# A graph network's second edge sweep written out without a loop, and one elementwise product cut into four

### What does this kernel compute?

```python
def _L1_gnn_ref(node_feats, edge_feats, chi_scalar, cutoffs, senders, receivers, ...):
    def _mlp(x, w0, b0, w1, b1):
        return jax.nn.silu(x @ w0 + b0) @ w1 + b1
    w_ij = _mlp(edge_feats, rad_w0, rad_b0, rad_w1, rad_b1)
    w_ij = w_ij + _mlp(chi_scalar, sph_w0, sph_b0, sph_w1, sph_b1)
    w_ij = w_ij.reshape(-1, H, HD)                      # H, HD = 8, 16
    q = (node_feats @ wq).reshape(-1, H, HD)[receivers]
    k = (node_feats @ wk).reshape(-1, H, HD)[senders]
    alpha = (q * w_ij * k).sum(axis=-1) / jnp.sqrt(jnp.float32(HD))
    alpha = alpha * cutoffs[:, None]
    v = (node_feats @ wv).reshape(-1, H, HD)[senders]
    out = jax.ops.segment_sum(alpha[..., None] * v, receivers, num_segments=n_nodes) / AVG_NUM_NEIGHBORS
    return out.reshape(n_nodes, D)
```

### What was edited?

On every engine the 51 steps of the second sweep are written out; the 11-turn loop inside the pass is gone, so that step numbers are constants but for the pass. And where the group's weights are the stored ones, VectorE's product with them is four instructions of 128 columns in place of one of 512; only the last signals.

```diff
-UNROLL2, LAST2 = 4, 4
...
-        def steps2(eng, step, p):
-            run_steps(eng, UNITS, step, p, UNROLL2, LAST2)
+        def steps2(step, p):
+
+            for c in range(UNITS):
+                step(Step(c, p=p, total=UNITS))
...
             with sp.Fori(0, n_pass2) as p:
-                steps2(sp, sweep2, p)
+                steps2(sweep2, p)
...
             with pool.Fori(0, n_pass2) as p:
-                steps2(pool, sweep2, p)
+                steps2(sweep2, p)
...
             with act.Fori(0, n_pass2) as p:
-                steps2(act, sweep2, p)
+                steps2(sweep2, p)
...
             with pe.Fori(0, n_pass2) as p:
-                steps2(pe, sweep2, p)
+                steps2(sweep2, p)
...
                 dve.wait_ge(s_qk, g.tick + 1)
                 if m is None:
                     dve.wait_ge(s_wload[s.slot(2)], (s.round(2) + 1) * 16)
-                    w = w_sb[:, s.slot(2), :]
-                else:
-                    dve.wait_ge(mlp2.s_w, m.tick + 1)
-                    w = w2_ps[m.slot(2)][:, :]
-                dve.tensor_tensor(prod[:, j, :], prod[:, j, :], w, ALU.mult).then_inc(s_qkw, 1)
+                    for t in range(TILES):
+                        own = slice(t * D, (t + 1) * D)
+                        last = dve.tensor_tensor(prod[:, j, own], prod[:, j, own], w_sb[:, s.slot(2), own], ALU.mult)
+                    last.then_inc(s_qkw, 1)
+                    return
+                dve.wait_ge(mlp2.s_w, m.tick + 1)
+                dve.tensor_tensor(prod[:, j, :], prod[:, j, :], w2_ps[m.slot(2)][:, :], ALU.mult).then_inc(s_qkw, 1)
...
             with dve.Fori(0, n_pass2) as p:
                 start_pass2(p)
-                steps2(dve, sweep2, p)
+                steps2(sweep2, p)
```

### Where does the old version spend its time?

How to read it: one execution, slowest core, us unless ns; L and a number is a source line. 1 busy time by engine, 2 the same in 40 slices (tenths; PEclk the granted TensorE clock), 3 DMA queues, 4 the chain that set the end, 5 groups by cost and what they waited for, 6 DMA issues and landing times.

```text
span 1676.1 us, 43517 instructions
## 1 busy us (share of the span) xinstructions
PE 1538.9 (92%) x12636; PEld 1429.3 (85%) x12636; DVE 1361.1 (81%) x3812; ACT 954.0 (57%) x1411; POOL 1217.6 (73%) x1202
## 2 busy tenths in 40 slices
PE   4499999999999869999999999999999999999995
PEld 3378988889898749998989898989898989898995
DVE  8997879788786548887888787888887888888886
ACT  3354656656465455665656565655565656565664
POOL 5777777777777257777777777777777777777771
PEclk9999999999999879999999999999999999999998
DMA  4133333343333376666666666666666666666663
GB/s 123 51 109 102 115 104 115 104 120 111 102 114 89 93 223 176 187 183 181 179 180 186 176 186 181 185 179 182 181 185 176 184 176 186 175 185 176 187 187 107
DMA packets 176755, 257.32 MB, mean 154 GB/s; under 512 B 80278, under 2 KB 91213, under 8 KB 176476
## 3 DMA queue, kind: packets, MB, share of 16 engines
q0 software_dynamic: 50240, 129.44, 27.7%
q1 hardware_dynamic: 123100, 124.61, 25.5%
q10 hardware_dynamic: 3264, 1.64, 0.3%
HBM read 232.76 MB, written 22.79 MB: 152 GB/s over the span
## 4 chain that ended last, share of the span: by engine, by line
PE 69%; POOL 11%; issue 7%; DVE 4%; DMA 3%; ACT 2%; DVEq 1%; SPq 0%; POOLq 0%; ACTq 0%
PE bank L1095 35%; PE bank L1103 13%; POOL arena L804 11%; PE bank L1077 9%; PE bank L1079 4%; PE bank L1134 3%; PE bank L1241 3%; PE bank L1125 1%; DMA arena<-xs_d,idx 1%; DMA idx<-in_src_e 1%; DVE xsplit L1472 1%; DVE late L1719 1%; ACT nodes L960 0%; DVE red L1736 0%; DVE late L1757 0%
## 5 line engine op out<-in xcount | busy, mean ns | idle before, releaser
L792 POOL DMA_INDIRECT arena<-kv_d,idx x808 | 800.7, 991 | 282.6 <-issue 271.9
L1095 PEld LDWEIGHTS bank<-w,hid 128*128 128x128 f32 x6464 | 783.2, 193 | 28.7 <-issue 3.5
L1095 PE MATMUL bank<-w,hid 128*128 128x128 f32 x6464 | 792.4, 276 | 1.7 <-ACT bank L892 1.7
L908 ACT ACTIVATE hid<-bank,b 128x512 f32<-128x512 f32 x808 | 500.4, 683 | 266.2 <-PE bank L1079 254.1
L804 POOL DMA_INDIRECT arena<-xs_d,idx x358 | 355.7, 993 | 114.4 <-issue 109.6
L1077 PE MATMUL bank<-xsplit,w_hi 128*128 128x512 f32 x808 | 347.1, 440 | 19.7 <-DVE xsplit L1472 19.6
L1472 DVE TENSOR_TENSOR xsplit<-xraw,xsplit 64x256 fp32r<-64x256 f32 x808 | 287.7, 413 | 8.6 <-ACT xsplit L900 2.3
L1103 PE MATMUL bank<-onehot,late 128*128 128x126 f32 x1616 | 220.9, 286 | 33.6 <-DVE late L1757 31.3
L1103 PEld LDWEIGHTS bank<-onehot,late 128*128 128x128 f32 x1616 | 198.2, 197 | 37.7 <-DVE late L1757 35.4
L892 ACT ACTIVATE bank<-b_full 128x512 f32<-128x512 f32 x199 | 119.2, 599 | 163.4 <-DVE late L1757 161.8
L900 ACT ACTIVATE xsplit<-xraw 64x1024 fp32r<-64x1024 f32 x202 | 210.7, 1044 | 2.0 <-DMA xraw<-in_sph_t 1.7
(11 more groups left out here) (163 smaller groups left out, 1353.2 us busy)
## 6 DMA issues: line engine op xcount, KB each, us to landing
xraw<-in_rad_t SPq DMA_DIRECT2D x207, 128.0 KB
xraw<-in_sph_t SPq DMA_DIRECT2D x414, 64.0 KB
late<-relrow_d SPq DMA_DIRECT2D x103, 256.0 KB
w_sb<-w_d SPq DMA_DIRECT2D x52, 256.0 KB
w_d<-w_sb SPq DMA_DIRECT2D x51, 256.0 KB
arena<-kv_d,idx POOLq DMA_INDIRECT x808
arena<-xs_d,idx POOLq DMA_INDIRECT x358
qwin<-q_d SPq DMA_DIRECT2D x101, 31.5 KB
```

The costliest lines, as they stand in the source:

```text
L792: pool.indirect_dma_start(gath[:, k, t * width:(t + 1) * width], None, table, bass.IndirectOffsetOnAxis(ap=idx[:, pair.slot(4), j * TILES ...
L908: act.activation(hid[:, s.slot(2), c, :], hid_ps[s.sub(4, c, 4 * s.total).slot(len(hid_ps))][:, :], ACT.Silu, bias=b0[:, c:c + 1]).then_in ...
L1095: mm = pe.matmul(w_ps[:, t * D:(t + 1) * D], hid[:, b, c, t * P:(t + 1) * P], w1[:, c, :], start=False, stop=(c == 3), skip_group_check=True)
```

### What were the times without the change?

| | |
|---|---|
| time, median of 3 | 1676.51 us (1674.52 to 1679.31) |
| profiled execution | 1677.95 us, span 1676.1 us |
| mean granted TensorE clock | 0.977 of full speed |
| PE busy | 1538.9 us (92%) |
| VectorE busy | 1361.1 us (81%) |
| ScalarE busy | 954.0 us (57%) |
| GpSimd busy | 1217.6 us (73%) |
| chain that ended last | PE 69%, POOL 11%, issue 7%, DVE 4%, DMA 3% |

### What was predicted before the run?

The prediction took GpSimd's chain of 808 gathers as the bound once the loop's pauses are gone. Its sum was 1676.5 - 3 (VectorE coming forward) - 3 (shorter pieces) = about 1670.5 us, range 1660 to 1676.

### Did it help?

The edit saved 0.78% of the run time.

The changed kernel takes 1665.57 us (median of 9 runs, 1655.46 to 1673.18); beside it the kernel before took 1678.31 us (9 runs, 1673.68 to 1682.78). The ratio is 0.9922, 95% interval 0.9895 to 0.9949: 0.8% faster, about 13 us. The two profiled executions lie nearer together: 1670.04 against 1677.95 us, spans 1668.1 against 1676.1 us.

A forecast was written before the change was run, and what follows sets the result against it.

The forecast's parts named there:

- the 31 us which PE waits in the loop's pauses: Second sweep, 640 to 1600 us: straight code should remove PE's 31.1 us of waits for VectorE's messages, ten waits.
- the 1652 us that it gave for gathers that do not bind: Whole kernel, if gathers were not the bound: the whole 31 us less 7 would show; no chance given.
- That GpSimd would not follow: Second sweep: GpSimd's 808 gathers keep their own pace, 1.296 us per gather, and do not follow PE's gain.
- The 10.7 us that it read as waits for VectorE: GpSimd's gathers in the second sweep: only 10.7 us of their waits are put down to VectorE.
- Where the gain would be lost: Product with gathered keys: VectorE stands waiting for gathers, and the other 28 us saved on PE turn into that wait.
- How far VectorE could come forward at the end, 3 us: Last product with gathered keys that opens a step, at 1642.70 us: VectorE can start it about 3 us earlier.
- 2 us for the last gather of a group to land: End of the sweep: gathers issued by about 1637.8 us were estimated to need 2 us to land.
- That shorter pieces would give the gathers 2 to 4 us back: Stored group's product in pieces: takes back 2 to 4 us of the about 34 us by which gathers are stretched.
- That the pieces cost about 0.2 us a step, hidden behind the gathers: Stored group's product on VectorE: pieces cost perhaps 0.2 us per step, 10 us in all, hidden behind the gather wait.
- 3 + 3 = 6 us: Whole kernel: about 3 us from VectorE coming forward and 3 us from shorter pieces, taken off 1676.5 us.

### Why was the prediction right?

The main cause: PE's chain with the loop's pauses in it bound the second sweep, and once the pauses are gone GpSimd's gathers bind it, only a little lower. With a quarter of the gathers left out the kernel before took 1680.1 us, no less than its usual 1680.3, and the changed kernel 1639.2 in place of 1665.6 us. Of the two parts of the change the straight sweep has the gain (alone 1668.3 us, ratio 0.9931), and the four pieces alone make the kernel 8 to 10 us slower (1688.4 us, ratio 1.0060).

**That the 31 us which PE waits in the loop's pauses would go: right, and too small.** VectorE's ten pauses and PE's ten waits for the message are gone from the trace. With the gathers thinned out and the product in one instruction, straight code took 1627.1 us against 1680.1 with the loop, 53 us. The prediction counted only the waits. After six of the ten pauses TensorE also ran at a granted clock of 0.50 to 0.56 (eight sums 2.08 us in place of 1.11), and PE's busy time was 18 us longer with the loop. For the same reason the 1652 us that it gave for gathers that do not bind was too high: with a quarter of them left out the changed kernel took 1639.2 us.

**That GpSimd would not follow: right.** It issues 808 gathers one after another, 0.988 us each in the mean (median 0.946) and 0.30 us of pause, and from first to last gather it took 1045.8 us before and 1043.5 after. The prediction saw this from the gathers' own idle time: an engine 73% busy by the page was, within the sweep, never held for long. The 10.7 us that it read as waits for VectorE were not even that: 35 pauses of the usual 0.3 us, and between the first and the last gather the pauses add up to the same, 246.1 us before and 245.9 after. So the gathers ran at their own pace in both kernels, without a wait; what the loop's pauses held back were the other engines. What sets the 0.946 and the 0.30 us was not tried.

**Where the gain would be lost: the wait came, mostly at another place.** The prediction had VectorE standing before its product with gathered keys. It does so at the end of the sweep (1.91 us, for a gather), but in the midst of it the gathers hold SyncE: its loads of indices wait 364.0 us for landed gathers (32.2 before), the feature loads queue behind them, ScalarE waits 68.7 us for features and PE 24.2 us for ScalarE. The ring of gathered rows is not what stalls; a queue that takes loads in order passes the wait on. That it is the effect of slow gathers and not their cause is shown by the changed kernel with a quarter of the gathers left out, in which ScalarE's wait falls to 2.0 us. What the order of that queue costs by itself, with all gathers in place, was not tried.

**How far VectorE could come forward at the end, 3 us: too large as room, and a term is missing behind it.** The prediction took 2 us for the last gather of a group to land. In the changed kernel that gather ends at 1635.27 us and the product that waits for it starts at 1638.30: 3.0 us. With these the room before the product was 1642.70 - 1637.8 - 3.0 = 1.9 us. It came forward by 4.4, because the gathers were 2.5 us earlier as well. Behind it the kernel before waited another 2.43 and 3.75 us for PE's sums and the changed kernel 2.24 us; this brought 3.6 us more, which the prediction put at nothing.

**That shorter pieces would give the gathers 2 to 4 us back: this term failed.** The gathers did take 2.3 us less from first to last (1045.8 and 1043.5 us), but not by the pieces: with the sweep straight and the product whole it was 1043.1 us. The term's size came out by luck. (The product is the stored group's, with its weights; the message is the product with its gathered values.) Added up from the timelines over the usual shortest of 0.945 us, gathers beside the product ran about 11 us longer when it was whole (straight sweep) and 1 us when it was cut, but those beside the stored group's message went from 1 to 14.5 us. In these executions, one of each kernel, the gathers fell against another long instruction instead; the timeline of the changed kernel (start us, us):

```profile
1440.87 0.69 DVE L1761 TENSOR_TENSOR late<-arena,alpha 128x512 f32<-128x512 f32 x1
...
1440.93 1.45 POOL L794 DMA_INDIRECT arena<-kv_d,idx  x1 [0.30 <-issue]
```

The product was also not where most of the stretch lay. Of the kernel before's 37 us only 6 fall to gathers beside it, and 21 to gathers beside the split of the feature block (`L1472`, four instructions of 0.41 us a group, which also read two operands from SBUF), which the change left alone; in the changed kernel it is still 17 of 35 us.

Nearly all of the stretch stands beside VectorE instructions that read two operands from SBUF. In the kernel before 214 of the 808 gathers overlap none of these, and none of the 214 runs more than 0.011 us longer. The Trainium skill ("SBUF — State Buffer", section "SBUF: two separate sides") says that such an instruction and a GpSimd one that reads SBUF take a shared pair of ports by turns, whole instruction by instruction. The trace agrees for the gather: one that starts 0.06 us behind the message of 0.69 us runs 0.51 us longer, and in the straight sweep with the product whole one that starts 0.19 us behind the product runs 0.37 us longer (at 1064 us). The other direction is not seen: in the traces with all gathers the whole message never took more than 0.73 us and the whole product never more than 0.74.

**That the pieces cost about 0.2 us a step, hidden behind the gathers: right.** Four pieces took 0.93 us against 0.69. With the loop they cost 8 to 10 us (1688.4 against 1678 to 1680), with the gathers thinned out 12 us (1639.2 against 1627.1), and in the changed kernel nothing that can be seen (1665.6 against 1668.3 without them).

**The sum.** 3 + 3 = 6 us were forecast; the profiled executions differ by 8.0 us, in the same order 1.9 of room, 2.5 of earlier gathers and 3.6 behind the product. The medians differ by about 13 us. The mechanism was right and that so small a sum came near was partly luck, since its terms erred both ways. Why the medians lie further apart than the traces is open: the changed kernel's runs spread over 18 us, and only one of them has a trace.

**What in a loop turn takes VectorE 3.2 us** (a branch, register work or the fetch of instructions) was not tried, and stays open. The Trainium skill ("Advanced Engine Details and Errata", section "Control Flow Timing") has about 108 ns for a compare-and-branch; the trace has ten pauses of 32.2 us together, so that figure alone does not price a turn.

### What carries over to other kernels?

Before pricing the removal of a stall, look for the engine that does not stall with the others: one whose idle time is all short and without a releaser runs at its own pace, and it is the next bound however low its busy share reads. To confirm it, thin out that engine's work in both versions; here that was worth 0 and 26 us. And cutting an instruction so that another engine can get in between costs time on its own chain at once (8 to 12 us here), while the gain can move away with the phase of the two engines. Add up first which instructions the other engine is held beside: here the one that was cut had 6 of 37 us.

### What did the runs show of the hardware?

- A hardware loop of 11 turns cost VectorE a pause of about 3.2 us a turn (ten, 32.2 us), and between 640 and 1600 us no other engine has a pause over 0.3 us without a releaser (one could hide in a wait); with a quarter of the gathers left out the loop cost 53 us in all (1680.1 against 1627.1).
- Of ten TensorE pauses of 2.8 to 4.0 us in one execution six were followed by about 3 us or more at a granted clock of about 0.50 and four by none; the lengths do not part the two (2.88 us was, 3.21 us was not).
- A gather of 0.946 us ran up to 0.51 us longer beside a VectorE instruction with two SBUF inputs, and at most 0.011 us longer where it overlapped none (214 gathers of the kernel before); over 808 gathers this came to 28 to 41 us in the five traces with all gathers, whatever was cut.
